# An LSTM layer on one core: gate sums and the tanh of the cell placed in PSUM

**Trace summary.** The page is one execution under the profiler, slowest core; times in us unless marked ns, Lnnn a source line. Parts: engine busy times, 40 slices in busy tenths (PEclk is TensorE's granted clock), DMA queues, the critical chain, the costliest instruction groups (busy, mean ns, idle before and its releaser), DMA issues.

```text
span 1904.3 us, 104897 instructions
## 1 busy us (share of the span) xinstructions
PE 1694.3 (89%) x45116; PEld 1060.4 (56%) x45116; DVE 1800.0 (95%) x9739; ACT 1106.4 (58%) x3985; POOL 169.1 (9%) x536
## 2 busy tenths in 40 slices
PE   1899999999999999999999999999999999999997
PEld 0555555555555555555555555555555555555554
DVE  8999999999999999999999999999999999999998
ACT  4555655555565555655555555565655555556564
POOL 0000000000000000000000000000000000000000
PEclk9999999999999999999999999999999999999999
DMA  5000000000000000000000000000000000000000
GB/s 205 14 26 20 20 25 20 20 23 23 20 20 26 20 20 24 21 20 20 25 20 20 26 20 20 20 26 20 20 26 20 20 23 23 20 20 26 17 12 14
DMA packets 39058, 48.96 MB, mean 26 GB/s; under 512 B 4416, under 2 KB 36160, under 8 KB 38592
## 3 DMA queue, kind: packets, MB, share of 16 engines
q1 hardware_dynamic: 37152, 37.77, 6.2%
q10 hardware_dynamic: 1440, 4.49, 0.6%
HBM read 25.46 MB, written 16.78 MB: 22 GB/s over the span
## 4 chain that ended last, share of the span: by engine, by line
DVE 78%; PE 19%; issue 2%; DMA 1%; ACTq 0%; DVEq 0%
DVE turned L498 22%; DVE products L511 12%; PE acc L299 12%; DVE preact L502 11%; PE acc L305 7%; DVE o_gate L516 6%; DVE h_halves L527 5%; DVE gates L521 4%; DVE h_halves L536 4%; DVE h_feat L531 3%; DVE x_halves L481 3%; DVE preact L506 3%; DVE out_ring L561 3%; DVE x_tops L572 2%; DMA wh<-in_wh 1%
## 5 line engine op out<-in xcount | busy, mean ns | idle before, releaser
L299 PE MATMUL acc<-wh_low,h_halves 128*32 128x256 f16 x16384 | 719.4, 274 | 165.6 <-DVE h_halves L527 165.1
L305 PE MATMUL acc<-wh_high,h_halves 128*32 128x256 f16 x16384 | 724.5, 275 | 0.0
L248 ACT ACTIVATE gates<-preact 128x96 f32<-128x96 f32 x1024 | 290.0, 283 | 641.8 <-DVE preact L502 641.8
L291 PE MATMUL x_acc<-wx_high,x_halves 128*32 128x512 f16 x8192 | 620.8, 380 | 1.1 <-ACT x_acc L222 1.1
L299 PEld LDWEIGHTS acc<-wh_low,h_halves 128*32 128x32 f16 x16384 | 383.8, 96 | 419.2 <-DVE h_halves L527 400.7
L498 DVE STREAM_TRANSPOSE turned<-acc 128x256 f32<-128x256 f32 x1024 | 458.5, 448 | 57.9 <-PE acc L305 52.0
L305 PEld LDWEIGHTS acc<-wh_high,h_halves 128*32 128x32 f16 x16384 | 342.6, 95 | 138.8
L291 PE MATMUL x_acc<-wx_low,x_halves 128*32 128x512 f16 x4096 | 399.2, 380 | 0.0
L225 ACT ACTIVATE acc<-x_acc,step_mask 128x512 f32<-128x512 f32 x512 | 328.1, 641 | 4.4 <-PE x_acc L291 4.4
L182 POOL TENSOR_TENSOR preact<-turned 128x32 f32<-128x32 f32 x512 | 165.9, 324 | 1729.9 <-DVE turned L498 1729.9
L258 ACT ACTIVATE cell_tanh<-gates 128x32 f32<-128x32 f32 x1024 | 227.1, 222 | 113.0 <-DVE gates L521 113.0
(11 more groups left out here) (67 smaller groups left out, 533.7 us busy)
## 6 DMA issues: line engine op xcount, KB each, us to landing
out<-out_ring SPq DMA_DIRECT2D x128, 128.0 KB, 2.1
x_ring<-in_x SPq DMA_DIRECT2D x120, 128.0 KB, 2.9
wx<-in_wx ACTq DMA_DIRECT2D x4, 512.0 KB, 8.0
wx<-in_wx SPq DMA_DIRECT2D x4, 512.0 KB, 8.0
wh<-in_wh SPq DMA_DIRECT2D x4, 512.0 KB, 16.6
wh<-in_wh ACTq DMA_DIRECT2D x4, 512.0 KB, 17.0
x_ring<-in_x SPq DMA_DIRECT2D x2, 512.0 KB, 16.5
b_rows<-in_b ACTq DMA_DIRECT2D x1, 256.0 KB, 21.2
```

The costliest lines, as they stand in the source:

```text
L248: act.activation(gates[par][n][:, 1:4, :], preact[n][:, 0:6].rearrange("p (g c) b -> p g (c b)", c=2), ACT.Tanh, scale=rescale[chunk % 2]) ...
L291: last = pe.matmul(x_acc[pair % 2][32 * j:32 * j + 32], x_halves[:, pair % (CHUNK // 2), c, half], w[:, c].rearrange("p (n q) g -> p q n g ...
L299: pe.matmul(acc[par][32 * j:32 * j + 32, n, 0:GL], h_halves[1 - par][:, c, 0:2], w_low["wh"][:, c, n * Q + j], start=False, stop=False, sk ...
L305: last = pe.matmul(acc[par][32 * j:32 * j + 32, n, 0:GL], h_halves[1 - par][:, c, 1:3], w_high["wh"][:, c, n * Q + j], start=False, stop=c ...
```

**Old kernel.**

- time, median of 3 runs: 1907.2 us (1907.05 to 1907.52)
- span of the profiled execution: 1904.3 us
- busy in that span: VectorE (DVE): 1800.0 us, 95%
- TensorE (PE): 1694.3 us, 89%
- ScalarE (ACT): 1106.4 us, 58%
- GpSimd (POOL): 169.1 us, 9%
- chain that ended last: DVE 78%, PE 19%, issue 2%, DMA 1%

**Computes.**

```python
xW = jnp.einsum('ntd,dg->ntg', x, Wx) + b

def step(carry, xw_t):
    prev_h, prev_c = carry
    a = xw_t + prev_h @ Wh
    i = jax.nn.sigmoid(a[:, :Hdim])
    f = jax.nn.sigmoid(a[:, Hdim:2 * Hdim])
    o = jax.nn.sigmoid(a[:, 2 * Hdim:3 * Hdim])
    g = jnp.tanh(a[:, 3 * Hdim:])
    next_c = f * prev_c + i * g
    next_h = o * jnp.tanh(next_c)
    return ((next_h, next_c), next_h)
...
x = x + lstm(x)
```

**Patch.** Three SBUF tiles are replaced. `preact` (the sums of three gates, 96 elements a partition for each half) and `cell_tanh` (32 elements) become slices of two PSUM tiles, `mailbox0` and `mailbox1`, one bank each; both halves of `preact` lie in the first, `cell_tanh` of each half in its own. The sum for the o gate, which GpSimd writes for one half, gets an SBUF tile of its own, `o_preact`. The banks come from `wh_sums`, which moves into a part of `acc`, and from `x_sums`, which moves into `mailbox1`. The small matmul that sums the maxima of x over the partitions, once in a chunk, is issued ahead of the input passes of its step and no longer behind them, and VectorE waits for it ahead of its second new cell and no longer at the end of the step.

```diff
-        preact = [sb(f"preact{n}", [128, 8, B], F32) for n in range(NG)]
+        o_preact = [sb(f"o_preact{n}", [128, 2, B], F32) for n in range(NG)]
-        cell_tanh = [sb(f"cell_tanh{n}", [128, 2 * B], F32) for n in range(NG)]
...
-        wh_sums = psum("wh_sums", [128, 512], F32)
-        x_sums = psum("x_sums", [128, 512], F32)
+        wh_sums = acc[0][:, 1, 0:4]
+        mailbox = [psum(f"mailbox{n}", [128, 512], F32) for n in range(NG)]
+        preact = [mailbox[0][:, 96 * n:96 * (n + 1)].rearrange("p (k b) -> p k b", b=B) for n in range(NG)]
+        x_sums = mailbox[1][:, 256:257]
+        cell_tanh = [mailbox[n][:, 480:480 + 2 * B] for n in range(NG)]
...
-                pool.tensor_tensor(preact[0][:, 6:8], turned[0][:, 6:8, 0, :], turned[0][:, 6:8, 1, :], ALU.add)\
+                pool.tensor_tensor(o_preact[0][:], turned[0][:, 6:8, 0, :], turned[0][:, 6:8, 1, :], ALU.add)\
...
-                    act.activation(gates[par][n][:, 1:4, :], preact[n][:, 0:6].rearrange("p (g c) b -> p g (c b)", c=2), ACT.Tanh,
+                    act.activation(gates[par][n][:, 1:4, :], preact[n].rearrange("p (g c) b -> p g (c b)", c=2), ACT.Tanh,
...
-                    act.activation(cell_tanh[n][:], gates[1 - par][n][:, 0, :], ACT.Tanh, scale=0.5)\
+                    act.activation(cell_tanh[n], gates[1 - par][n][:, 0, :], ACT.Tanh, scale=0.5)\
...
+                if at == 6 and chunk + 1 < CHUNKS:
+                    pe.wait_ge(x_top_ready, chunk + 2)
+                    pe.matmul(x_sums, ones_16[:], x_top[:], start=True, stop=True).then_inc(x_sum_ready, 1)
                 if t + 1 < T:
                     pair = (t + 3) // 2
...
-                if at == 6 and chunk + 1 < CHUNKS:
-                    pe.wait_ge(x_top_ready, chunk + 2)
-                    pe.matmul(x_sums[:, 0:1], ones_16[:], x_top[:], start=True, stop=True).then_inc(x_sum_ready, 1)
...
-                    dve.tensor_tensor(preact[n][:, 0:6], turned[n][:, 0:6, 0, :], turned[n][:, 0:6, 1, :], ALU.add)\
+                    dve.tensor_tensor(preact[n], turned[n][:, 0:6, 0, :], turned[n][:, 0:6, 1, :], ALU.add)\
...
-                    dve.tensor_tensor(preact[n][:, 6:8], turned[n][:, 6:8, 0, :], turned[n][:, 6:8, 1, :], ALU.add)\
+                    dve.tensor_tensor(o_preact[n][:], turned[n][:, 6:8, 0, :], turned[n][:, 6:8, 1, :], ALU.add)\
...
                 high_of_h(0)
+                if at == 6 and chunk + 1 < CHUNKS:
+                    dve.wait_ge(x_sum_ready, chunk + 2)
                 new_cell(1)
...
                 elif at == 6:
-                    dve.wait_ge(x_sum_ready, chunk + 2)
                     x_bound_of()
```

More of the change, by code:

```diff
@@ L252, in last_gate @@
                     act.wait_ge(o_preact_ready[n], t + 1)
-                    act.activation(gates[par][n][:, 4, :], preact[n][:, 6:8].rearrange("p c b -> p (c b)"), ACT.Tanh,
+                    act.activation(gates[par][n][:, 4, :], o_preact[n][:].rearrange("p c b -> p (c b)"), ACT.Tanh,
                                    scale=rescale[chunk % 2]).then_inc(o_ready, 1)
@@ L420, in x_bound_of @@
             def x_bound_of():
-                dve.tensor_scalar(x_bound[:], x_sums[:, 0:1], TINY, None, ALU.max).then_inc(scale_step, 1)
+                dve.tensor_scalar(x_bound[:], x_sums, TINY, None, ALU.max).then_inc(scale_step, 1)
             def x_exponent_of():
@@ L524, in high_of_h @@
                 def high_of_h(n):
-                    og, ct = (k[n][:].rearrange("p (c b) -> p c b", b=B) for k in (o_gate, cell_tanh))
+                    og, ct = (k.rearrange("p (c b) -> p c b", b=B) for k in (o_gate[n][:], cell_tanh[n]))
                     dve.wait_ge(h_parts_ready[n], 2 * (t + 1))
```

**After the run.** The kernel now needs 1.8% less time.

The changed kernel takes 1873.1 us (median of 4 runs, 1872.67 to 1873.48) against 1907.16 us of the kernel before on the same chip: a ratio of 0.982, 95% interval 0.981 to 0.983, or 34 us less. The span of the profiled execution is 1870.8 us. The time forecast was 1880 us, in a range of 1840 to 1914.

A forecast was written before the change was run, and what follows sets the result against it. The prediction took a VectorE-ScalarE relay to bound each 3.62 us step: twice (30 - 5) ns for the pairs, plus 10, less 10, gives 50 ns a step, about 26 us over 512 steps; 1880 us, range 1840 to 1914.

The forecast's parts named there:

- The relay as the limit: Steady loop: VectorE and ScalarE hand work to and fro, so the pair add and tanh lies on the path twice a step.
- The margin of about 0.06 us behind the second transpose: First half of the units: the add and tanh of three gates are hidden only by about 0.06 us there.
- The pair's size: Add and tanh of three gates: tanh reading PSUM 30 ns less, add writing PSUM 5 ns more, counted twice a step.
- The tanh of the cell: Tanh writing PSUM: about 10 ns a step from the shorter second branch, less 10 ns for reads by products of h.
- the branch of the second half: Second tanh of the cell: its branch is only some 0.03 us longer than TensorE's own work, so gains count little.
- The earlier small sum: Sum of the maxima of x, one step in 16: falls into TensorE's idle time, so it changes nothing.
- The way to a slower kernel: VectorE's PSUM write costs 50 ns more: each pair loses 20 ns, reads 10, about 1933 us; slower overall given 0.21.

**Why the prediction was right.**

**The main cause** is the gate sums' place. With them alone in PSUM the kernel takes 1882.7 us, against 1907.1 us with neither tile there: 24.4 of the 34 us. ScalarE's tanh of three gates takes 250 ns where it took 283, VectorE's add ahead of it 264 where it took 255, and the products of the gates start 24 to 26 ns sooner, twice in a step.

**The relay as the limit: right, with one row misread.** The prediction said that the add and the tanh lie on the path twice a step, with VectorE waiting for ScalarE both times. With the sums of the second half alone in PSUM the kernel took 1894.6 us, 12.5 us less than with none, and the first half brought as much again. These are the rows of the kernel before on which the two waits rest:

```profile
1002.96 0.45 DVE L498 STREAM_TRANSPOSE turned<-acc 128x256 f32<-128x256 f32 x1
1003.08 0.28 ACT L248 ACTIVATE gates<-preact 128x96 f32<-128x96 f32 x1 [0.77 <-DVE preact L502]
...
1003.39 0.23 DVE L511 SCALAR_TENSOR_TENSOR products<-gates 128x64 f32<-128x64 f32 x1
...
1003.95 0.18 DVE L506 TENSOR_TENSOR preact<-turned 128x32 f32<-128x32 f32 x1
```

For the second half the prediction called VectorE idle from about 1004.06 to 1004.14, but the sum for the o gate (L506) runs there until 1004.13. Rows of VectorE overlap, so they do not show the wait by themselves. The starts do: the products begin 32 to 33 ns after the end of the tanh in both halves, before and after the change. The margin of about 0.06 us behind the second transpose, which it named for the first half, was enough for that half's 22 to 26 ns.

**The pair's size: right in sum.** It put 30 ns less on the tanh that reads PSUM and 5 ns more on the add that writes it, 25 ns net; measured were 33 less and 9 more, 24 net. The 30 ns were a weak estimate, made from the fixed part of a copy that writes PSUM, with a different function; that they came within 3 ns of the measured size was in part luck. The Trainium skill, Advanced Engine Details and Errata, section The Read-Write Bubble, says that ScalarE is closer to PSUM and VectorE closer to SBUF. For these two instructions the traces agree, with 33 ns less and 9 ns more. For VectorE's two products, which took 4 ns less with one input in PSUM, they do not.

**The tanh of the cell: this step missed.** The prediction gave the branch of the second half 10 ns a step, since it is only some 30 ns longer than TensorE's own passes, and took 10 ns off again because VectorE's products of h would read PSUM more slowly: nothing in sum. With this tile alone in PSUM the kernel took 1897.2 us, 9.8 us less, or 19 ns a step. Two terms were off. The reads are not dearer: the two products went from 188 to 184 and from 184 to 180 ns. And the branch used 17 ns in the stretch ahead of TensorE's last passes, not 10. That the branch would give only a part was right, but not for the reason given: the second half's tanh is 30 ns shorter, and the product that reads it starts only 12 ns sooner, because it also needs the o gate that VectorE makes, which now ends last (35 ns ahead of the product, where the tanh ends 50 ns ahead of it). TensorE's own eight passes, the limit that the prediction named, take 218 to 219 ns, and the stretch they lie in still takes 222 ns: this limit was close, but not reached. The Trainium skill, ScalarE: Activation LUTs, section Step-by-step: what each stage is for, states that writing to PSUM is faster for ScalarE than writing to SBUF. The traces agree: 192 against 222 ns with this tile alone moved, 199 ns in the full change.

**The earlier small sum: this step missed, by little.** The prediction put it at nothing, since the sum falls into TensorE's idle time once in 16 steps. The small matmul does, but VectorE's wait for it ahead of the second new cell is not free: the new cell starts 70 ns later there (188 against 118 ns after the instruction ahead of it), although the matmul had ended 1.4 us earlier. Such a step takes 3690 ns in the mean and not 3612, about 2.4 us over the 31 steps that have it. All other steps are 3 ns shorter than before, by a part of the change that no run sets apart. So with everything of the change but the two places the kernel took 1907.1 us against 1905.6 us of the kernel before on that chip, a ratio of 1.0008 with an interval of 0.9999 to 1.0018: no difference that is clear of noise.

**The sum.** Forecast were 50 ns a step and 26 us, rounded to 1880 us; measured were 67 ns and 34 us, 1873.1 us. The gate sums bring 48 ns and the tanh of the cell 20 ns, the rest of the change 3 ns in most steps, and the small sum's wait takes back some 5 ns in the mean of all steps. So the 17 ns that the forecast lacks are in the main the tanh of the cell. The way to a slower kernel, a write of VectorE to PSUM that costs 50 ns more, did not come about, as the write costs 9 ns more.

**What to carry to other kernels.**

In this kernel ScalarE and VectorE pass a small tile to and fro, and each waits for the other, so the time of each access counted in full, also where VectorE looks 95% busy: a tile of 96 elements that VectorE writes and ScalarE reads was worth 24 ns for each handover in PSUM. Price both sides of the tile, the writer and the reader, and count how often the pair lies on the path. Then ask for each gain what else the waiting instruction needs: a tanh that ended 30 ns sooner was used for only 12 ns, because the product that reads it also needs another result of VectorE's, which then ended last. And price a wait by its place: on the path it cost 70 ns here, though what it waited for had long been done.

**What was not expected of the hardware.**

VectorE's products of 32 elements got 4 ns shorter when one of their inputs lay in PSUM (188 to 184 and 184 to 180 ns), while its one-element operation on PSUM took 5 to 6 ns longer than another on SBUF (151 against 146 ns before, 153 against 147 after), an operation of another kind. A single pair of different operations was thus no price for a read.

The duration of an instruction on ScalarE also depends on its neighbour. The tanh of the o gate, whose operands stay in SBUF, took 221 ns before and 226 ns once the tanh of three gates ahead of it read PSUM, and the tanh of the cell, with both operands in SBUF, went from 222 to 226 ns in the same way where the gate sums alone lay in PSUM. Starts, not durations, show what was gained.
